# A slot gathered by TensorE: one-hot tiles for spans of 7 nodes, in three of four chunks

**Profile.** One profiled execution on the slowest core, in us unless ns is written; L12 is line 12 of the kernel. 1 busy time (PEld: TensorE's weight loads), 2 busy tenths in 40 slices (PEclk: granted clock), 3 DMA queues, 4 the chain that ended last, 5 costly groups with the idle time before them and its releaser, 6 DMA issues.

```text
span 4155.3 us, 81173 instructions
## 1 busy us (share of the span) xinstructions
PE 2146.4 (52%) x21634; PEld 2093.1 (50%) x21634; DVE 3272.8 (79%) x3965; ACT 1314.9 (32%) x988; POOL 3106.5 (75%) x3282
## 2 busy tenths in 40 slices
PE   4206556555655555556555655565555555655410
PEld 4206556555555555555554655565555555655310
DVE  7358888888788878888888888878887888888753
ACT  3203323333333333323332333333333333333320
POOL 6777777777777777777777777777777777777757
PEclk7556666666666666666666666666666666666655
DMA  7614545444544444545454544454445454545445
GB/s 207 207 23 142 151 137 156 143 150 140 154 142 150 143 150 142 148 136 159 142 151 135 158 142 145 141 158 143 146 142 155 139 149 139 159 138 155 133 126 145
DMA packets 244560, 604.83 MB, mean 146 GB/s; under 512 B 128364, under 2 KB 153158, under 8 KB 226950
## 3 DMA queue, kind: packets, MB, share of 16 engines
q1 hardware_dynamic: 126322, 378.12, 26.0%
q0 software_dynamic: 106208, 220.78, 22.8%
q10 hardware_dynamic: 11700, 3.09, 0.5%
HBM read 364.03 MB, written 237.65 MB: 145 GB/s over the span
## 4 chain that ended last, share of the span: by engine, by line
POOL 53%; issue 21%; DVE 14%; DMA 7%; PE 3%; ACT 2%; SPq 1%; ACTq 0%; POOLq 0%; DVEq 0%
POOL rows L532 50%; DVE banks L1098 5%; DVE sums L1003 4%; DMA rows<-table,src_c 4%; DMA src_c<-in_src 2%; POOL seeds L535 2%; POOL dump L532 1%; ACT fade_w L772 1%; PE banks L669 1%; PE banks L628 1%; DMA dump<-running,last_idx 1%; DVE arena L1047 1%; DVE arena L923 1%; PE banks L621 1%; ACTq L755 0%
## 5 line engine op out<-in xcount | busy, mean ns | idle before, releaser
L532 POOL DMA_INDIRECT rows<-table,src_c x2972 | 2811.9, 946 | 911.0 <-issue 895.1
L678 PE MATMUL banks<-arena 128*128 128x132 bf16 x17934 | 1319.8, 247 | 587.7 <-DVE arena L1047 587.7
L678 PEld LDWEIGHTS banks<-arena 128*128 128x128 bf16 x17934 | 1298.1, 112 | 611.2 <-DVE arena L1047 607.2
L669 PE MATMUL banks<-wscore,feat_c 128*128 128x8 f32 x3250 | 714.4, 362 | 1170.2 <-DVE banks L1098 1147.7
L669 PEld LDWEIGHTS banks<-wscore,feat_c 128*128 128x128 f32 x3250 | 702.8, 332 | 1192.4 <-DVE banks L1098 1077.4
L780 ACT ACTIVATE dump<-sums 128x3300 f32<-128x3300 f32 (+1 forms) x126 | 769.0, 6103 | 1402.2 <-DVE sums L1003 1402.2
L1003 DVE TENSOR_TENSOR_SCAN sums<-fade_w,banks 128x1716 f32<-128x1716 f32 (+1 forms) x252 | 932.7, 3701 | 8.8 <-DVE banks L1098 0.2
L1047 DVE TENSOR_TENSOR arena<-banks,node_id 128x3200 bf16<-128x3200 f32 x244 | 823.5, 3417 | 29.0 <-PE banks L688 29.0
L1098 DVE TENSOR_TENSOR banks<-rows,banks 128x1650 f32<-128x1650 f32 (+2 forms) x252 | 757.5, 3006 | 0.0
L772 ACT ACTIVATE fade_w<-fade 128x3432 f32<-128x3432 f32 (+1 forms) x126 | 383.7, 3046 | 81.3 <-DVE fade L1088 78.8
L764 ACT ACTIVATE expd<-expo 128x100 f32<-128x100 f32 (+1 forms) x126 | 36.0, 286 | 967.1 <-DVE expo L1079 967.0
(11 more groups left out here) (163 smaller groups left out, 1029.6 us busy)
## 6 DMA issues: line engine op xcount, KB each, us to landing
running<-dump SPq DMA_DIRECT2D x124, 1700.0 KB
feat_c<-in_feats SPq DMA_DIRECT2D x125, 832.0 KB
own<-table SPq DMA_DIRECT2D x6016, 0.5 KB
own<-table ACTq DMA_DIRECT2D x5760, 0.5 KB
rows<-table,src_c POOLq DMA_INDIRECT x2972, 3.5
rows<-in_x SPq DMA_DIRECT2D x21, 448.0 KB, 4.1
table<-arena SPq DMA_DIRECT2D x14, 462.0 KB, 5.8
out<-fade_w SPq DMA_DIRECT2D x14, 448.0 KB, 4.7
```

The lines of the kernel that those rows point to most:

```text
L532: return pool.indirect_dma_start(to, None, rows_of, bass.IndirectOffsetOnAxis(ap=idx, axis=0))
L669: last = pe.matmul(banks[:, 7, SCORES + i * 2 * H:SCORES + (i + 1) * 2 * H], feat_c[:, b, i, :], wscore[:, :, :].rearrange("p a h -> p (a ...
L678: last = pe.matmul(lifted_at[bank], one_hot[:, i, k - first, :], parted[:, k, a, :], start=(k == 0 and a == 0), stop=(k == KT - 1 and a == 2))
```

**Starting point.**

- time, median of 3 (lowest to highest): 4158.83 us (4157.6 to 4159.58)
- profiled execution: its time, its span: 4157.36 us, 4155.3 us
- VectorE busy: 3272.8 us (79%)
- GpSimd (POOL) busy: 3106.5 us (75%)
- TensorE (PE) busy: 2146.4 us (52%)
- ScalarE busy: 1314.9 us (32%)
- TensorE's granted clock, mean: 0.66
- chain that ended last: GpSimd, issue, VectorE, DMA, TensorE: 53%, 21%, 14%, 7%, 3%

**Task.**

```python
h = jnp.maximum(_layernorm(x, axis=-1), 0.0)
h = (h @ W_node.T).reshape(num_nodes, H, HD)
e = (edge_features @ W_edge.T).reshape(num_edges, H, HD)
h_src, h_tgt = h[src], h[tgt]
att = jnp.sum(jnp.concatenate([h_src, h_tgt, e], axis=-1) * a, axis=-1)
att = jnp.where(att > 0, att, 0.2 * att)
m = jnp.maximum(jax.ops.segment_max(att, tgt, num_segments=num_nodes), 0.0)
ex = jnp.exp(att - m[tgt])
denom = segment_sum(ex, tgt) + (num_edges - deg)[:, None] * jnp.exp(-m)
w = ex / denom[tgt]
h_prime = segment_sum(w[:, :, None] * h_src, tgt)
return x + h_prime.reshape(num_nodes, H * HD)
```

**Patch.** A one-hot tile stands for a span of 7 consecutive nodes: 14 tiles in place of 98 for one lift. Each is multiplied with 7 table rows side by side (924 columns, in two matmuls of 512 and 412), for three bf16 parts. The result holds 7 candidate rows for each partition; VectorE multiplies them with a mask of 7 and sums over the 7. A lift is done within one chunk for the chunk behind it, in three of four chunks, and the gathers of those chunks are 23. The masks and spans' first nodes are worked out in the first stage, in which input loads 6 to 13 share two semaphores.

```diff
+SPAN = 7
-    LIFTS = (T - 3) // 2
+    SPANS = KT // SPAN
...
+        def x_of(g):
+            return (g, 16) if g < 6 else (6 + (g - 6) // 4, 16 * 4)
...
-            return b == 1 and not (isinstance(t, int) and (t < 3 or t > 2 * LIFTS + 1))
+        def has_lift(t, r):
+            return r != 0 and not (isinstance(t, int) and (t < ROUND_OF - 1 or t >= T - 1))
+        def next_lift(t, r):
+            return r != ROUND_OF - 1 and not (isinstance(t, int) and (t < ROUND_OF - 2 or t >= T - 2))
+        def lifts_to(r, turn):
+            return OWN_A_ROUND * turn + r - 2
...
# GpSimd, gather_chunk
-                for c in range(CUT if last else CHUNK if own_of(t, r) is None else LIFT if has_lift(t, b) else CHUNK - 1):
+                for c in range(CUT if last else LIFT if has_lift(t, r) else CHUNK if own_of(t, r) is None else CHUNK - 1):
...
# TensorE
-            def lift_part(t, b, i, bank):
-                pe.wait_ge(hot_made, 2 * t + i + 1)
-                first, end = PIECES[2 * b + i]
-                for k in range(first, end):
+            def spread_next(t, r, turn):
+                if r == 0 or isinstance(t, int) and t == ROUND_OF - 2:
+                    pe.wait_ge(lift_in, 16 * (turn + 1))
+                pe.matmul(lift_spread_at, ones[0:1, :], lift_row[0:1, r, :], start=True, stop=True).then_inc(lift_spread, 1)
+            def lift_next(t, r, turn):
+                count = lifts_to(r + 1, turn)
+                pe.wait_ge(hot_made, count)
+                at_least(pe, chosen_ready, count - 1)
+                for g in range(SPANS):
                     for a in range(3):
-                        last = pe.matmul(lifted_at[bank], one_hot[:, i, k - first, :], parted[:, k, a, :], start=(k == 0 and a == 0), stop=(k == KT - 1 and a == 2))
+                        for lo in range(0, SPAN * W, BANK):
+                            hi = min(lo + BANK, SPAN * W)
+                            last = pe.matmul(spans_at[:, lo:hi], one_hot[:, g, :], parted[:, g, a, lo:hi], start=(g == 0 and a == 0), stop=(g == SPANS - 1 and a == 2))
                 last.then_inc(hot_used, 1)
             def score_and_lift(t, b, before, r, turn):
+                if next_lift(t, r):
+                    spread_next(t, r, turn)
                 score_chunk(t, b, before)
+                if next_lift(t, r):
+                    lift_next(t, r, turn)
...
# ScalarE, weigh_fetch_empty
-                    act.activation(rows[:, 1, LIFT, :], lifted_at[1 - r // 2], ACT.Copy).then_inc(lift_taken, 1)
...
# VectorE, list_own: 8 small steps on [128, 93] and [128, 93 x 7] give lift_first and lift_mask
...
# VectorE, chunk
+                if next_lift(t, r):
+                    dve.wait_ge(lift_spread, lifts_to(r + 1, turn))
+                    dve.tensor_tensor(one_hot[:, :, :], lift_spread_at[:, None, :].to_broadcast([P, SPANS, P]),
+                                      node_id[:, 0:KT:SPAN, None].to_broadcast([P, SPANS, P]), ALU.is_equal).then_inc(hot_made, 1)
                 dve.wait_ge(tgt_filled, t + 1)
                 dve.wait_ge(scores_ready, T if part else t + 1)
                 dve.tensor_tensor(att_t, banks[:, 7, ...], tgt_t[:, :, 1:slots], ALU.add).then_inc(added, 1)
-                    for i, (first, end) in enumerate(PIECES[2 * b:2 * b + 2]):
-                        at_least(dve, hot_used, 2 * t + i - 1)
-                        dve.tensor_tensor(one_hot[:, i, 0:end - first, :], lift_spread_at[:, None, :].to_broadcast([P, end - first, P]),
-                                          node_id[:, first:end, None].to_broadcast([P, end - first, P]), ALU.is_equal).then_inc(hot_made, 1)
+                if has_lift(t, r):
+                    count = lifts_to(r, turn)
+                    dve.tensor_copy(lift_now[:, :], lift_mask[:, bass.ds(OWN_A_ROUND * turn + r - 1, 1), :].rearrange("p o k -> p (o k)")).then_inc(masked, 1)
+                    dve.wait_ge(masked, count)
+                    dve.wait_ge(hot_used, count)
+                    dve.tensor_tensor(chosen[:, :, :], spans_at.rearrange("p (k w) -> p k w", k=SPAN), lift_now[:, :, None].to_broadcast([P, SPAN, W]), ALU.mult).then_inc(chosen_ready, 1)
+                    dve.wait_ge(chosen_ready, count)
+                    dve.tensor_reduce(rows[:, b, LIFT, :], chosen[:, :, :].rearrange("p k w -> p w k"), AX_X, ALU.add).then_inc(lifted, 1)
                 dve.wait_ge(added, t + 1)
-                if has_lift(t, b):
-                    dve.wait_ge(lift_taken, before)
+                if has_lift(t, r):
+                    dve.wait_ge(lifted, lifts_to(r, turn))
```

More of the change, by code:

```diff
@@ L36 @@
 LIFT = CHUNK - 2
-PIECES = ((0, 25), (25, 50), (50, 74), (74, 98))
-BLOCK = 13
+SPAN = 7
 GROUP = 7
@@ L82, in gnn_kernel @@
     own_ids = nc.dram_tensor("own_ids", (OWN, P), I32).ap()
-    lift_ids = nc.dram_tensor("lift_ids", (LIFTS + 1, P), F32).ap()
+    lift_ids = nc.dram_tensor("lift_ids", (OWN, P), F32).ap()
     table_v = table.rearrange("(p k) w -> p k w", p=P)
@@ L173, in gnn_kernel @@
         own_t = sb("own_t", [OWN, P], I32)
-        lift_f = sb("lift_f", [P, LIFTS + 1])
-        lift_t = sb("lift_t", [LIFTS + 1, P])
-        lift_row = sb("lift_row", [1, 2, P])
+        lift_f = sb("lift_f", [P, OWN])
+        lift_first = sb("lift_first", [P, OWN])
+        lift_off = sb("lift_off", [P, OWN])
+        lift_mask = sb("lift_mask", [P, OWN, SPAN])
+        lift_now = sb("lift_now", [P, SPAN])
+        lift_t = sb("lift_t", [OWN, P])
+        lift_row = sb("lift_row", [1, OWN_A_ROUND, P])
         own = sb("own", [P, OWN_A_ROUND, W])
@@ L209, in gnn_kernel @@
         PARTED = KT * 3 * W // 2
-        parted = arena[:, 0:PARTED].bitcast(BF16).rearrange("p (k a w) -> p k a w", k=KT, a=3)
-        one_hot = arena[:, PARTED:ARENA].bitcast(BF16).rearrange("p (b k e) -> p b k e", b=2, e=P)
-        staged_rows = ((0, 26, fade_flat), (26, 52, sums_flat), (52, 77, rows[:, 1, :, :].rearrange("p c w -> p (c w)")), (77, KT, dump_flat))
+        HOT = SPANS * P // 2
+        parted = arena[:, 0:PARTED].bitcast(BF16).rearrange("p (g a n) -> p g a n", g=SPANS, a=3)
+        one_hot = arena[:, PARTED:PARTED + HOT].bitcast(BF16).rearrange("p (g e) -> p g e", e=P)
+        chosen = arena[:, PARTED + HOT:PARTED + HOT + SPAN * W].rearrange("p (k w) -> p k w", k=SPAN)
+        staged_rows = ((0, 3, fade_flat), (3, 6, sums_flat), (6, 9, rows[:, 1, :, :].rearrange("p c w -> p (c w)")), (9, 11, arena[:, PARTED:ARENA]), (11, SPANS, dump_flat))
         src_all = feat_c[:, :, :, :].rearrange("p b i e -> p (b i e)").bitcast(I32)[:, 0:RUN]
@@ L241, in gnn_kernel @@
         SCORES = 128
-        lifted_at = (banks[:, 4, 0:W], banks[:, 6, 0:W])
-        lift_spread_at = banks[:, 5, 0:P]
+        BANK = 512
+        spans_at = banks[:, 4:6, :].rearrange("p a n -> p (a n)")[:, 0:SPAN * W]
+        lift_spread_at = banks[:, 6, 0:P]
         assert H2 * HW * SLOTS <= 4 * 512 and H * CHUNK <= SCORES
@@ L254, in gnn_kernel @@
         cleared, spread_a, vectors, weights_ready = sem("cleared"), sem("spread_a"), sem("vectors"), sem("weights_ready")
-        x_in = [sem(f"x_in{g}") for g in range(NG)]
+        x_in = [sem(f"x_in{i}") for i in range(8)]
         shifted, held, halved = sem("shifted"), sem("held"), sem("halved")
@@ L278, in gnn_kernel @@
             sem("src_all_in"), sem("own_picked"), sem("own_turned"), sem("own_scaled"), sem("own_out"), sem("own_sp_in"), sem("own_act_in"))
-        stage_in, stage_end_in, lift_in, lift_spread = sem("stage_in"), sem("stage_end_in"), pair("lift_in"), sem("lift_spread")
-        hot_made, hot_used, lift_taken = sem("hot_made"), sem("hot_used"), sem("lift_taken")
+        stage_in, stage_end_in, lift_in, lift_spread = sem("stage_in"), sem("stage_end_in"), sem("lift_in"), sem("lift_spread")
+        hot_made, hot_used, masked, chosen_ready, lifted, lift_step = sem("hot_made"), sem("hot_used"), sem("masked"), sem("chosen_ready"), sem("lifted"), sem("lift_step")
         own_in, queue_past = [pair(f"own_in{j}_") for j in range(OWN_A_ROUND)], sem("queue_past")
@@ L342, in gathered @@
         def gathered(t, r, turn):
-            even = 2 * CHUNK - 1
             if r % 2:
                 return LIFT * (2 * turn + (r + 1) // 2) + 1
[L348 to L352, removed]
-            return b == 1 and not (isinstance(t, int) and (t < 3 or t > 2 * LIFTS + 1))
+            if isinstance(t, int) and t == 0:
+                return CHUNK
+            return (CHUNK + LIFT) * turn + 2 + (CHUNK if r == 0 else CHUNK + LIFT)
+        def has_lift(t, r):
[4 more added lines that the diff above has]
+            return OWN_A_ROUND * turn + r - 2
         def places(at, size):
@@ L396, in _ @@
             for g in range(NG):
-                sp.dma_start(x_all[g % 2][:, g // 2 * GROUP * D:(g // 2 + 1) * GROUP * D], x_v[:, g * GROUP * D:(g + 1) * GROUP * D]).then_inc(x_in[g], 16)
```

(65 more changed lines are left out.)

**Predicted.** GpSimd's issue of gathers, 1.25 us each, was taken to bound the chunk loop. 4158.8 - 37.5 (30 gathers fewer) - 1 (2 us of setup against waits taken back) = about 4120 us, range 4106 to 4146.

**After the run.** The kernel now needs 0.82% less time.

The changed kernel takes 4124.67 us (median of 4, 4121.84 to 4127.62), the kernel before 4158.82 us (median of 4, 4157.6 to 4159.58): a ratio of 0.9918, 95% interval 0.9901 to 0.9935. That is 34.2 us less. 4120 us was predicted, with a range of 4106 to 4146.

The account below looks back on a forecast made before the run.

Parts of the forecast that it names:

- One gather costs 1.25 us, and 30 fewer are all on the path: GpSimd's gathers in the chunk loop: 94 instead of 95 per four chunks, removing 30 x 1.25 = 37.5 us.
- VectorE gets lighter, which costs and brings nothing: VectorE's one-hot and lift work per four chunks: some 27 us becomes 15 us; longer waits for rows cost nothing.
- the ring (scores, product, lift, next scores): TensorE's cycle with VectorE per lifted chunk: 5.7, about 1, about 18.5 us, next scores; about 26 us against 28.75 us.
- The way to a slower kernel that the prediction named: TensorE's clock stays low: lift 24 us, ring 31.5 us over 91 lifted chunks, about 4370 us; chance of slower 0.12.
- 2 us more setup, less a little of the 11 us of waits for node ids: First stage: 2 us added by small VectorE steps and shared semaphores; GpSimd's 11.0 us of other waits partly won back.

**Why the prediction was right.**

**The main cause.** GpSimd issues the gathers of table rows one behind another at 1.25 us each (946 ns busy, 0.30 us between two), nearly without any other wait, from the first stage to the last chunk, but for one break of 128.6 us behind the first chunk's gathers, most of which goes to 98 gathers of other data. The change takes 30 of 2972 away, 37.5 us, since in 30 more of the 125 chunks TensorE makes the rows of one slot (a lift) in place of a gather, and the kernel took 34.2 us less (4158.82 to 4124.67 us). With the 30 gathers put back and all else of the change kept it took 4159.5 us; with span tiles but only two lifts for four chunks, so 2972 gathers, 4157.0 us; with the gathers left out and VectorE loaded again by 458 us, 4122.7 us; with the gathers left out and a third more columns in each lift, 4122.8 us. TensorE was busy for 1944 us in one of these kernels and for 2783 us in another, VectorE for 2756 to 3370 us. The time follows the number of gathers and not the work of VectorE or TensorE.

**"One gather costs 1.25 us, and 30 fewer are all on the path": right.** In the trace the last gather of table rows starts at 3947.9 us in place of 3985.9 us, 38.0 us earlier: 1.1 us because the first one starts earlier (140.1 for 141.2 us), the other 36.9 us because there are fewer. What counts as busy of a gather is its issue: 946 ns, while the rows of the nine gathers whose landing the trace of the changed kernel holds were in 2.5 to 6.2 us after the gather's start. That the profile's interval of such a DMA ends when its descriptors are written, not when the data has moved, is what the Trainium skill states (Perfetto Trace Analysis, DMA Instruction — SWDGE (GPSIMD)); the landing times agree.

**"VectorE gets lighter, which costs and brings nothing": right.** The prices were near: 2.00 us for the one-hot tiles (1.9 forecast), 0.18 + 1.12 + 1.85 us for mask, product and sum, 5.15 us for a lift (5 forecast). That less work of VectorE brings nothing is shown by the kernel in which it was loaded again: 4122.7 us. The sum reads its 924 elements with a step of 528 bytes and takes 1.85 us, the product reads as many in order and takes 1.12 us. The Trainium skill says that reads that leave a 16-byte line of SBUF each time pay for it (SBUF — State Buffer, Door 1: The DMA port swizzle (why `[64,N]` ≈ `[32,N]`)); the two rows go that way, but they are different operations, the product reads PSUM and not SBUF, and no run here changed the step alone.

**"A lift takes about 18.5 us and the ring (scores, product, lift, next scores) about 26 us against 28.75 us for 23 gathers, which fits with little to spare": the lift was right, the ring's sum came out partly by luck.** The lift took 18.8 us at the median (17.9 to 19.6 us), and from one product to the next 26.7 us (2092.44 to 2119.18 us). But the parts are others than forecast: in that stretch the scores took 3.59 us and not 5.7 us, and TensorE then waited 4.02 us and not about 1 us, since VectorE was still at the sums of the chunk before and then at the next one-hot tiles. With a third more columns in each lift, 24.3 us for a lift and a ring of 29.5 us, the kernel still took 4122.8 us. So 28.75 us did not bound each chunk by itself: VectorE's waits for rows gave way, the fourth chunk has no lift, and scores right behind a lift took 3.0 us instead of 5.7 us. The way to a slower kernel that the prediction named (the clock stays low, a lift of 24 us, a ring of 31.5 us, 4370 us in all) took every us above 28.75 us as lost; a lift of that length was run and cost nothing, but at a high clock and with a ring that was only 0.7 us too long. How long a ring has to be before it costs time, no run shows.

**"2 us more setup, less a little of the 11 us of waits for node ids": two small terms that the runs don't bear out.** The first gather of table rows started at 140.1 us in the changed kernel and at 141.2 us before, but in the four other kernels with the new setup at 141.7 to 143.3 us: one trace of each can't tell a cost of 2 us from nothing. The other term had nothing to give. The 11.3 us over the run (6.7 us after) are 37 (22) gaps of about 0.30 us, which the profile puts down to the ids and which are as long as the gap ahead of any other gather:

```profile
2016.43 0.94 POOL L532 DMA_INDIRECT rows<-table,src_c  x1 [0.30 <-DMA src_c<-in_src]
2017.68 0.94 POOL L532 DMA_INDIRECT rows<-table,src_c  x1 [0.30 <-issue]
```

**What was missed: 3 us come back behind the last gathers.** In the profiled executions the span falls by 35.4 us (4155.3 to 4119.9), not by the 38.0 us that the last gather of rows gains: from its start to the end it takes 172.0 us, before 169.4 us. The prediction had no term for this. (The profiled execution of the changed kernel is the fastest of its four, so the span falls by more than the 34.2 us between the medians.) The chain that ended last names the place, the landing of the last gather of the chunk before the final one. In the kernel before it reads (start us, length us, what):

```profile
3954.70 2.62 DMA rows<-table,src_c
...
3971.16 3.74 DVE sums L1003
```

and in the changed kernel:

```profile
3916.63 5.82 DMA rows<-table,src_c
...
3936.54 3.74 DVE sums L1035
```

The same gather takes 5.82 us to land in place of 2.62 us, and the rest of the chain follows it alike (the last long scan ends 20.2 us after the gather's start in the kernel before and 23.7 us after it in the changed one). The difference stands beside it in the engines' work in order of time. In the kernel before:

```profile
3954.70 0.94 POOL L532 DMA_INDIRECT rows<-table,src_c  x1 [0.30 <-issue]
...
3957.17 0.34 SPq L478 DMA_DIRECT2D running<-dump  x1
```

In the changed kernel:

```profile
3916.06 0.34 SPq L499 DMA_DIRECT2D running<-dump  x1
3916.63 0.94 POOL L553 DMA_INDIRECT rows<-table,src_c  x1 [0.30 <-issue]
```

The store of an earlier chunk's running sums (1700 KB) is issued at 3957.17 us before, 2.5 us behind the start of that gather, when its rows are almost in. In the changed kernel it is issued at 3916.06 us, 0.6 us ahead of the gather at 3916.63 us. Two other kernels with three lifts for four chunks have the store 0.6 us ahead of that gather and 0.1 us behind its start, and the rows landed in 5.8 and 6.6 us; span tiles with two lifts have it 3.1 us behind, and they landed in 2.5 us. These kernels wait 24.7 to 25.6 us ahead of the first gather behind the loop where the gathers landed late, and 21.5 and 21.8 us where they did not. The kernel with VectorE loaded again waits 24.1 us for another reason: there VectorE was still at its added sums until 3924.9 us, 5.4 us behind the gather's start, and not waiting for the rows. In the loop such a delay is hidden in VectorE's waits, at its end nothing hides it. That the store causes the late landing is read from the times of these five traces; no run moved the store alone.

**What to carry to other kernels.**

Where one queue issues without a pause, count what it issues: here the change was worth nearly the number of issues that it removed, times the pace between two of them (busy time plus the short gap), and the work that replaced them was free because it ended inside the waits that the other engines already had. Before a wait in a profile is counted as something to win, hold its length against the ordinary gap: waits of 0.30 us in a row of 0.30 us gaps are none. A ring through several engines that is a little longer than one step's budget need not be a loss (29.5 us against 28.75 us here); compare it with the budget of a whole round, and with the waits that can give way. And look at the end of the loop by itself: a delay that the loop hides shows there once.

**What the runs showed that was not expected.**

The time of the score matmuls (26 of 8 columns each) went with the granted clock: 5.7 us at 0.50, 3.0 us at 1.00, when they follow a lift of 24 us without a pause. So the busier TensorE made its own small matmuls cheaper here.

GpSimd's pace did not change with what VectorE did beside it: 946 ns for one gather with VectorE busy 71% of the span and 946 ns with 82%.
